# Bias rows by a broadcast transfer, y chunks in four groups, and another order in the ramp

### Which function is being tuned?

```python
att   = softmax(mlp(cond))                          # 32 x 8
agg_w = einsum('bk,koi->boi', att, weight[..., 0])  # 128 x 128 per batch
agg_b = att @ bias_k                                # 128 per batch
y     = einsum('boi,bih->boh', agg_w, x) + agg_b[:, :, None]
routing = softmax(y @ gate_w.T)
out = x + (y * (routing @ in_scale)) @ sign(W).T * (routing @ out_scale) + bias
```

### What does the change do?

- The bias rows of all batches are made once, by one product (attention weights times the eight bias rows), copied to SBUF and stored as a table in DRAM. From batch 1 on, each batch's row is brought into one of two buffers `bias_y` by a transfer that reads the row for all 128 partitions; the bias product and its copy remain for batch 0 alone.
- The 16 y chunks, one after every second main product before, go in four groups of four, one after every eighth.
- In the ramp the mixing for batch 1 stands behind `z_halves` of batch 0, no longer ahead of it; the fillers ahead of the routing transpose change, and eight more follow the input scale products.

```diff
@@ -35,7 +35,6 @@
 
-    BIAS_AT = 0
     Y_AT = 4
@@ -69,7 +68,7 @@
         mixed_b = sb("mixed_b", [P, P])
-        bias_y = sb("bias_y", [P, T])
+        bias_y = [sb(f"bias_y{i}", [P, T]) for i in range(2)]
 
@@ -104,6 +103,8 @@
         att_wide = results[0][0:B, 0:B * E].rearrange("b (c e) -> b c e", e=E)
+        bias_kept = results[1][0:B, 0:P]
+        bias_table = nc.dram_tensor("bias_table", (B, P), F32, kind="Internal").ap()
         scales_in = out_scale[:, 0:2 * NW].rearrange("p (s w) -> p s w", s=2)
@@ -138,8 +139,13 @@
         mixed_ready = sem("mixed_ready")
+        mixed_b_ready = sem("mixed_b_ready")
         bias_mm = sem("bias_mm")
         bias_y_ready = sem("bias_y_ready")
+        bias_table_mm = sem("bias_table_mm")
+        bias_table_kept = sem("bias_table_kept")
+        bias_table_stored = sem("bias_table_stored")
+        bias_y_in = [sem(f"bias_y_in{i}") for i in range(2)]
         y_mm = sem("y_mm")
@@ -225,6 +231,10 @@
                       .then_inc(x_in[odd][n], DMA)
+                    if n == 0:
+                        sp.dma_start(bias_y[odd][:, :],
+                                     bias_table[bass.ds(b + 2, 1), :].rearrange("o t -> (o t)")
+                                     .partition_broadcast(P)).then_inc(bias_y_in[odd], DMA)
 
@@ -292,9 +302,9 @@
 
-            def keep_bias(q):
-                act.wait_ge(bias_mm, q + 1)
-                nc.scalar.activation(bias_y[:, :], bias_sum, ACT.Copy).then_inc(bias_y_ready, 1)
+            def keep_first_bias():
+                act.wait_ge(bias_mm, 1)
+                nc.scalar.activation(bias_y[0][:, :], bias_sum, ACT.Copy).then_inc(bias_y_ready, 1)
 
@@ -334,9 +344,15 @@
                                  accum_out=total[0:B, :]).then_inc(att_exp, 1)
+            act.wait_ge(bias_table_mm, 1)
+            nc.scalar.activation(bias_kept, main[1][0:B, 0:P], ACT.Copy).then_inc(bias_table_kept, 1)
+            act.wait_ge(bias_table_kept, 1)
+            act.dma_start(bias_table, bias_kept).then_inc(bias_table_stored, DMA)
             sign_pieces(2)
-            keep_bias(0)
+            keep_first_bias()
             sign_pieces(4)
+            act.wait_ge(bias_table_stored, DMA)
+            act.dma_start(bias_y[1][:, :], bias_table[1, :].partition_broadcast(P)).then_inc(bias_y_in[1], DMA)
             keep_gate_parts(0)
@@ -352,7 +368,6 @@
                     return
-                keep_bias(q)
                 if loading:
@@ -375,10 +390,16 @@
         def _(pe):
-            def bias_product(q):
-
-                pe.wait_ge(mixed_ready, 2 * q + 2)
+            def first_bias_product():
+
+                pe.wait_ge(mixed_b_ready, 1)
                 nc.tensor.matmul(bias_sum, ones[:, :], mixed_b[:, :], start=True, stop=True).then_inc(bias_mm, 1)
+
+            def bias_table_product():
+
+                pe.wait_ge(att_kept, 2)
+                nc.tensor.matmul(main[1][0:B, 0:P], attT[:, :], mix_b, start=True, stop=True)\
+                  .then_inc(bias_table_mm, 1)
 
@@ -396,7 +417,6 @@
 
-                pe.wait_ge(bias_y_ready, q + 1)
                 for c in range(NC):
@@ -453,27 +473,37 @@
 
-            with pe.Fori(0, WARM_UP // 8):
-                for _ in range(8):
-                    nc.tensor.matmul(main[0][:, 0:P], unit[:, :], unit[:, :], start=True, stop=True)
-
-            bias_product(0)
+            def keep_warm(rounds):
+                with pe.Fori(0, rounds):
+                    for _ in range(8):
+                        nc.tensor.matmul(main[0][:, 0:P], unit[:, :], unit[:, :], start=True, stop=True)
+
+            keep_warm(2)
+            bias_table_product()
+            keep_warm(WARM_UP // 8 - 2)
+
+            first_bias_product()
             for c in range(NC):
...
             pe.wait_ge(gates_in, DMA)
+            pe.wait_ge(bias_y_ready, 1)
             gate_chunks(0)
...
 
-            for _ in range(3):
+            for _ in range(4):
                 nc.tensor.matmul(main[0][:, :], stack[:, 0, 0:P], stack[:, 1, :], start=True, stop=True)
-            for _ in range(3):
-                nc.tensor.matmul(by_chunk(main[0]), unit[:, :], unit[:, :].unsqueeze(1).to_broadcast([P, GC, P]),
-                                 start=True, stop=True)
-            for _ in range(2):
-                nc.tensor.matmul(main[0][:, 0:2 * P], stack[:, 0, 0:P], stack[:, 1, 0:2 * P], start=True, stop=True)
+            for _ in range(4):
+                nc.tensor.matmul(main[0][0:66, :], stack[:, 0, 0:66], stack[:, 1, :], start=True, stop=True)
             route_transpose(0)
             in_scale(0, 0)
+
+            for _ in range(4):
+                nc.tensor.matmul(by_chunk(main[0]), stack[:, 0, 0:P],
+                                 stack[:, 1, 0:P].unsqueeze(1).to_broadcast([P, GC, P]), start=True, stop=True)
+            for _ in range(4):
+                nc.tensor.matmul(main[0][:, :].rearrange("p (t c) -> p t c", c=2), stack[:, 0, 0:P],
+                                 stack[:, 1, 0:2].unsqueeze(1).to_broadcast([P, NW // 2, 2]), start=True, stop=True)
 
@@ -500,10 +530,9 @@
                     at = m - later
-                    if at == BIAS_AT:
-                        bias_product(q)
-                    if at in range(Y_AT, Y_AT + 2 * NC, 2):
-                        y_chunk(q, pair + odd, nxt, (at - Y_AT) // 2)
+                    if at in range(Y_AT, Y_AT + 2 * NC, 2 * GC):
+                        for c in range((at - Y_AT) // 2, (at - Y_AT) // 2 + GC):
+                            y_chunk(q, pair + odd, nxt, c)
                     if at == GATE_AT:
@@ -523,10 +552,8 @@
                   .then_inc(mix_steps, 1)
-                nc.vector.tensor_scalar(mixed_b[0:E, :], mix_b, attT[:, bass.ds(q, 1)], None,
-                                        ALU.mult).then_inc(mix_steps, 1)
-
-                base = 2 * E * q + 2
+
+                base = (2 * E - 1) * q + 1
                 for k in range(E):
@@ -543,12 +570,15 @@
 
-            def y_sum(q, g):
+            def y_sum(q, pair_q, odd, g, first=False):
                 dve.wait_ge(y_mm, NG * q + g + 1)
                 if g == 0:
-                    dve.wait_ge(bias_y_ready, q + 1)
+                    if first:
+                        dve.wait_ge(bias_y_ready, 1)
+                    else:
+                        dve.wait_ge(bias_y_in[odd], DMA * pair_q)
                 nc.vector.tensor_tensor(y[:, group(g), :], by_chunk(ring[g]),
-                                        bias_y[:, :].unsqueeze(1).to_broadcast([P, GC, T]),
+                                        bias_y[odd][:, :].unsqueeze(1).to_broadcast([P, GC, T]),
                                         ALU.add).then_inc(y_ready, 1)
@@ -625,6 +655,7 @@
             dve.wait_ge(att_kept, 2)
+            nc.vector.tensor_scalar(mixed_b[0:E, :], mix_b, attT[:, 0:1], None, ALU.mult).then_inc(mixed_b_ready, 1)
             dve.wait_ge(mixes_in, DMA)
@@ -636,10 +667,10 @@
             for g in range(NG):
-                y_sum(0, g)
+                y_sum(0, 0, 0, g, first=True)
             routing(0)
+            z_halves(0, 0)
             mix(1)
-            z_halves(0, 0)
 
@@ -648,7 +679,7 @@
                     for g in range(NG):
-                        y_sum(q, g)
+                        y_sum(q, pair + 1, nxt, g)
                 finish(b, odd, 0, first=early and odd == 0)
```

### What did one profiled run look like?

The page is one execution under the profiler, slowest core; times in us unless marked ns, Lnnn a source line. Parts: engine busy times, 40 slices in busy tenths (PEclk is TensorE's granted clock), DMA queues, the critical chain, the costliest instruction groups (busy, mean ns, idle before and its releaser), DMA issues.

```text
span 1186.6 us, 19160 instructions
## 1 busy us (share of the span) xinstructions
PE 1169.7 (99%) x7010; PEld 952.2 (80%) x7010; DVE 600.3 (51%) x1417; ACT 217.9 (18%) x456; POOL 178.9 (15%) x148
## 2 busy tenths in 40 slices
PE   6999999999999999999999999999999999999998
PEld 5778888888888888888888888888888888888876
DVE  5445555445555455554445554555544555544541
ACT  4731111111111111111111111111111111111110
POOL 1310111110111100111101111101111011111010
PEclk9999999999999999999999999999999999999999
DMA  9921111211111112112112111121121121111100
GB/s 334 390 84 54 71 54 53 66 52 59 68 52 57 53 53 71 53 53 71 53 53 71 53 53 53 53 71 56 50 71 53 53 71 53 53 63 53 62 36 36
DMA packets 46047, 86.50 MB, mean 73 GB/s; under 512 B 4432, under 2 KB 4688, under 8 KB 45904
## 3 DMA queue, kind: packets, MB, share of 16 engines
q1 hardware_dynamic: 46032, 86.29, 21.5%
HBM read 52.72 MB, written 33.55 MB: 73 GB/s over the span
## 4 chain that ended last, share of the span: by engine, by line
PE 97%; ACT 1%; DVE 1%; DMA 0%; issue 0%; DVEq 0%; ACTq 0%
PE main L492 81%; PE ring L392 10%; PE small L404 3%; PE ring L428 2%; PE ring L437 1%; ACT signs L287 1%; PE small L381 1%; PE main L458 0%; PE small L411 0%; DVE mixed L541 0%; DMA mlp_in<-in_mlp 0%; ACT halves L293 0%; PE small L416 0%; ACT L333 0%; PE ring L451 0%
## 5 line engine op out<-in xcount | busy, mean ns | idle before, releaser
L492 PE MATMUL main<-signs,halves 128*128 128x512 f32 x4096 | 1095.7, 406 | 4.5 <-DVE halves L556 3.9
L492 PEld LDWEIGHTS main<-signs,halves 128*128 128x128 f32 x4096 | 720.0, 189 | 136.2 <-issue 17.9
L265 POOL TENSOR_TENSOR xs<-xs,bias_rows 128x512 f32<-128x512 f32 x128 | 175.2, 1401 | 951.5 <-PE ring L392 922.9
L392 PEld LDWEIGHTS ring<-mixed,xs 128*128 128x128 f32 x1024 | 190.3, 188 | 43.0 <-issue 0.4
L550 DVE TENSOR_TENSOR y<-ring,bias_y 128x512 f32<-128x512 f32 x128 | 88.5, 692 | 263.1 <-PE ring L392 263.1
L594 DVE TENSOR_TENSOR results<-main,out_scale 128x512 f32<-128x512 f32 x128 | 88.0, 687 | 219.9 <-PE main L492 219.8
L392 PE MATMUL ring<-mixed,xs 128*128 128x128 f32 x1024 | 193.8, 273 | 0.0
L598 DVE TENSOR_TENSOR results<-results,xs 128x512 f32<-128x512 f32 x128 | 121.1, 946 | 13.3
L293 ACT ACTIVATE halves<-y 128x512 fp32r<-128x512 f32 x128 | 79.9, 633 | 179.8 <-DVE y L561 179.8
L320 ACT ACTIVATE out_scale<-ring 128x512 f32<-128x512 f32 x128 | 69.5, 599 | 181.8 <-PE ring L437 96.7
L556 DVE TENSOR_TENSOR halves<-y,halves 128x512 fp32r<-128x512 f32 x128 | 88.3, 690 | 11.2 <-ACT halves L293 4.9
(11 more groups left out here) (69 smaller groups left out, 176.0 us busy)
## 6 DMA issues: line engine op xcount, KB each, us to landing
xs<-in_x SPq DMA_DIRECT2D x128, 256.0 KB, 3.2
out<-results SPq DMA_DIRECT2D x128, 256.0 KB, 2.5
w_loaded<-in_ffn_wT SPq DMA_DIRECT2D x16, 1024.0 KB, 9.6
bias_rows<-in_ffn_bias SPq DMA_DIRECT2D x1, 1024.0 KB, 13.7
out_scale<-in_scales SPq DMA_DIRECT2D x1, 512.0 KB, 4.8
mix_w<-in_mixT SPq DMA_DIRECT2D x1, 512.0 KB, 5.8
mlp_in<-in_mlp SPq DMA_DIRECT2D x1, 217.0 KB, 2.6
gate<-in_gate_w SPq DMA_DIRECT2D x1, 64.0 KB, 2.4
```

Source lines behind the costliest of these rows:

```text
L265: nc.gpsimd.tensor_tensor(xs[odd][:, columns(n)], xs[odd][:, columns(n)], bias_rows[:, columns(n)], ALU.add).then_inc(x_biased, 1)
L392: done = nc.tensor.matmul(ring[g][:, chunk(c % GC)], xs[odd][:, chunk(c)], mixed[:, :], start=True, stop=True)
L492: done = nc.tensor.matmul(main[n % 2][:, :], halves[odd][:, k, half, :], signs[:, n, k, :], start=(m % MM == 0), stop=(m % MM == MM - 1))
```

### How long did it take before?

| | us |
|---|---|
| time before, median of 3 runs (lowest to highest) | 1188.07 (1187.88 to 1188.19) |
| the profiled execution: its own time | 1188.41 |
| its span in the profile | 1186.6 |
| TensorE busy with products (PE) | 1169.7 (99%) |
| TensorE loading weights (PEld) | 952.2 (80%) |
| VectorE busy | 600.3 (51%) |
| ScalarE busy | 217.9 (18%) |
| GpSimd busy | 178.9 (15%) |

### Did it help?

The kernel now needs 1.0% less time.

The changed kernel takes 1175.74 us (median, 1175.34 to 1176.56) against 1188.13 us; the ratio is 0.9895, 95% interval 0.9883 to 0.9907. It is 12.4 us faster; 8.0 us had been forecast, and the time lies 0.8 us under the stated range.

The account below looks back on a forecast made before the run. TensorE never waits in the steady part, so time is the sum of its products plus the ramp: 1188.1 - 7.4 (bias products) - 0.6 (ramp) = 1180.1 us, grouping zero; range 1176.5 to 1184.

Parts of the forecast that it names:

- The bias product: Steady batches from the second on: each loses one bias product of 0.24 us on TensorE, 31 of them 7.4 us.
- Grouping: Steady batches: y chunks in groups counted zero, since a chunk cost 0.226 us between main products and 0.224 back to back.
- The feared opposite: Steady batches: float32 bursts expose weight loads, 0.1 us in each of 4 groups, 12.4 us, giving 1192.5 us; slower 0.04.
- The ramp: Before the steady part: first z no longer waits 1.8 us for the second mixing, but y chunks do; 0.6 us gained.
- The late fillers: Ramp: fillers may keep the clock up, where the first 13 main products ran at 0.38 us each; no separate gain given.
- the bias table's product: Ramp: the product adds some 0.3 us ahead of the first y chunk.
- The clock behind the stall: Ramp: a stall where the second batch's y chunks wait for the mixing may lower the clock again; no separate size.
- The broadcast transfer: Steady batches: the transfer of the bias row has more than a batch of slack.

### Why was the prediction right in direction and too small?

**Main cause.** The kernel is faster because TensorE, which never waits in the steady part, has less to do in each batch: 35.75 us in place of 36.14. From the second batch's scale products to the last's these are 30 batches, and 11.6 of the 12.4 us. Two things make up the 0.39 us, and each was undone alone. With one unused bias product put back per batch the kernel took 1183.41 us, 7.7 more than the changed 1175.74. With the y chunks placed one by one again it took 1179.87 us, 4.1 more. With both undone the batch was 36.14 us again.

**The bias product: right.** The forecast priced it at 0.24 us by the starts of its neighbours, 7.4 us in all. Among single chunks it is worth 36.14 - 35.90 = 0.24 us; put back among groups it cost 0.28 us in the trace, and 0.26 by the times; the main products of the first two groups behind it are slower too. The forecast counted 31 batches; in the first of them TensorE now waits ahead of the y chunks, so there a product put back is hidden.

**Grouping: the step that failed.** The forecast counted zero: a y chunk between main products came out at 0.226 us, one in the back-to-back run of the first batch at 0.224. The first price leans on a main product of 0.23 us, a mean of 36 of which the first few are slower. In a long row main products start 0.227 us apart (131 in 29.85 us); with that the lone chunk comes out at 0.232, and 0.008 us more for each of 16 chunks in 30 batches is 3.8 us. An error of 0.01 us in such a price is 0.01 x 16 chunks x 31 batches = 5 us, so the rounded difference could not show a zero. The measured term is 0.15 us a batch, 4.1 us in the kernel's time, and it accounts for nearly all of the 4.4 us that the forecast was off. It goes with the number of turns between main products and float32 chunks: 16 turns gave a batch of 35.90 us, 8 gave 35.81, 4 gave 35.75, which is 12 to 13 ns a turn as a mean. With the bias product in place grouping is worth less, 36.14 - 36.03 = 0.11 us. That y is ready earlier does not matter, since TensorE has no wait there to lose. Much of it lies in the main products: the first few behind a turn start mostly 228 to 236 ns apart in place of 227, and between single chunks they never get to 227. Why a product behind a turn is slower stays open. The feared opposite, bursts that expose weight loads, did not occur: four chunks and eight main products take 2.72 us grouped and 2.744 us apart.

**The ramp: right in sign, mechanism partly wrong.** Counted: 0.6 us. With only the ramp and the transfers left of the change the kernel took 1186.81 us against 1188.36, ratio 0.9988 (0.9978 to 0.9997), which is 1.5 us; in the traces of before and after it is about 0.7 us at the second batch's first y chunk. The gain is the order of mixing and z: from the scale products to that chunk it was 11.32 us before, 9.65 after, and 11.15 with the order alone put back, in the one execution of that kernel. The forecast had the chunk wait for the mixing; the last to release it was ScalarE's copy of the output scale (33.29, half a microsecond long), which stood behind signs that ran from 29.50 to 33.38. The mixing ended at 33.59, so the two are close. The late fillers do not show in the median: without them 1175.79 us. The 0.3 us for the bias table's product was too little: in the trace of after it holds TensorE from 11.53 to 12.09, 0.56 us. More than that varies with the 32 fillers behind it, which took 3.59 us there and 2.57 with only the ramp and the transfers left. So the first batch's y chunks started anywhere from 14.77 to 15.92 us in the traces with that product, against 14.97 before, and how much of the ramp's gain is left in a run depends on it. Why the fillers differ is not shown; the traces have no record of the granted clock before 13.4 us.

**The clock behind the stall.** The forecast feared that waiting for the y chunks may lower the clock. It does so in some executions: after the same 1.95 us of standing still the granted clock stayed at 1.00 in the changed kernel, and read 0.50, the lower level of 1.2 GHz, with the chunks in pairs. That cost about 1.7 us of the first step. The Trainium skill, "TensorE: Matmul & The Clock Gate" (HAM oscillation — how this bites in real kernels), says that idle gaps between bursts of products, once long enough, throw the clock back; these traces agree that a gap can, and show that one and the same gap may or may not.

**The broadcast transfer: right.** It lands 3.6 us after its issue (median) with more than a batch of time, and with the bias product and the single chunks back, but the transfers still in place, the batch is the 36.14 us of before.

### What carries over to other kernels?

Where an engine never waits, every nanosecond of a repeated step is time: price it by the period of the whole batch, from start to start over many steps, since a difference of two rounded prices times 500 repetitions has an error of microseconds. When products of different kinds share TensorE, place the rarer kind in groups; here each turn saved gave about 12 ns as a mean. A price taken as the mean of a short row also contains the slow products at its start. A per-batch product that only spreads a small row is better made once and brought by a transfer when the queues have room.

### What did the runs show of the hardware?

- A turn from main products to float32 chunks and back costs TensorE 12 to 13 ns as a mean (steady batches of 35.900, 35.807 and 35.753 us with 16, 8 and 4 turns), though weight loads overlap and no wait is shown. Main products of 128 x 512 start 227 ns apart in a long row, and the first few behind a turn mostly 228 to 236 ns.
- The same stall of 1.95 us was followed by the full clock in the changed kernel and with single chunks, and by half of it with pairs, where the two stretches behind it read 0.50 and 0.65, and with the mixing ahead of z (0.56 in the first).
- Reading one 512-byte row from DRAM for all 128 partitions, 64 KB in all, lands in 3.6 us (median) and leaves the batch unchanged.
